# Score pieces of several heads in one PSUM bank, with one maximum instruction per bank

**Profiler page.** The page is one execution under the profiler, slowest core; times in us unless marked ns, Lnnn a source line. Parts: engine busy times, 40 slices in busy tenths (PEclk is TensorE's granted clock), DMA queues, the critical chain, the costliest instruction groups (busy, mean ns, idle before and its releaser), DMA issues. The chain is left out here.

```text
span 2681.4 us, 30177 instructions
## 1 busy us (share of the span) xinstructions
PE 2193.9 (82%) x10649; PEld 842.9 (31%) x10649; DVE 1505.3 (56%) x3298; ACT 1345.3 (50%) x1923; POOL 835.0 (31%) x909
## 2 busy tenths in 40 slices
PE   3799867678999886777998987767899998677789
PEld 1223332224433242222443234222343224322244
DVE  2564356676565255676655525667655544576642
ACT  1145437784234534787324454578523454367932
POOL 1012214552422212454331121355232112145534
PEclk9599876678999986668899989657799998775789
DMA  4200131102500023100420002210061002301012
GB/s 132 67 19 2 53 92 30 34 1 63 136 21 20 1 80 95 35 1 1 131 85 23 2 17 84 74 35 1 13 156 44 19 2 71 84 21 34 1 47 88
DMA packets 67847, 128.33 MB, mean 48 GB/s; under 512 B 11396, under 2 KB 24836, under 8 KB 63076
## 3 DMA queue, kind: packets, MB, share of 16 engines
q1 hardware_dynamic: 67696, 126.40, 17.0%
HBM read 109.99 MB, written 15.20 MB: 47 GB/s over the span
## 5 line engine op out<-in xcount | busy, mean ns | idle before, releaser
L1323 DVE TENSOR_REDUCE mx<-ps 128x1 f32<-128x512 f32 (+3 forms) x1248 | 639.2, 552 | 466.4 <-PE ps L663 356.2
L1069 ACT ACTIVATE pr<-ps 128x1024 f32<-128x1024 f32 (+3 forms) x672 | 515.4, 804 | 424.3 <-PE ps L733 422.1
L660 PE MATMUL ps<-kop,qop 72*128 72x512 bf16 (+6 forms) x1248 | 444.2, 378 | 134.8 <-DVE mx L1323 103.2
L733 PE MATMUL ps<-qop,kop 75*128 75x512 bf16 (+7 forms) x1344 | 405.6, 366 | 110.2 <-DVE wb L1383 41.9
L1610 POOL TENSOR_SCALAR_AFFINE_SELECT pr<-pr 128x512 f32<-128x512 f32 x224 | 146.2, 653 | 802.4 <-ACT pr L1069 801.6
L779 PE MATMUL ps<-pr,vt 128*32 128x512 f32 (+3 forms) x2688 | 346.8, 593 | 8.2 <-POOL pr L1610 7.1
L1130 ACT ACTIVATE pr<-ps 128x512 f32<-128x512 f32 x224 | 133.8, 597 | 344.9 <-PE ps L886 281.3
L660 PEld LDWEIGHTS ps<-kop,qop 72*128 72x128 bf16 (+1 forms) x1248 | 124.3, 102 | 529.8 <-DVE mx L1323 320.5
L733 PEld LDWEIGHTS ps<-qop,kop 75*128 75x128 bf16 (+1 forms) x1344 | 122.1, 105 | 342.8 <-ACT pr L1069 119.4
L896 PE MATMUL ps<-pr,w_down 128*128 128x512 f32 x384 | 197.8, 600 | 3.1 <-POOL pr L1601 3.1
L663 PE MATMUL ps<-maskqk,identb 128*128 128x128 bf16 x832 | 200.1, 248 | 0.0
(11 more groups left out here) (313 smaller groups left out, 3102.4 us busy)
## 6 DMA issues: line engine op xcount, KB each, us to landing
wb<-gates_scratch SPq DMA_DIRECT2D x192, 256.0 KB, 3.3
kop<-kparts_scratch SPq DMA_DIRECT2D x32, 576.0 KB
qop<-qparts_scratch SPq DMA_DIRECT2D x96, 192.0 KB
on<-hmax_scratch SPq DMA_DIRECT2D x8, 1024.0 KB, 5.6
kparts_scratch<-on SPq DMA_DIRECT2D x12, 256.0 KB, 2.9
qparts_scratch<-on SPq DMA_DIRECT2D x12, 256.0 KB, 4.5
qparts_scratch<-wb SPq DMA_DIRECT2D x12, 192.0 KB
kparts_scratch<-wb SPq DMA_DIRECT2D x12, 192.0 KB
```

Of the source, the lines that this page charges most:

```text
L660: mm = pe.matmul(o, qop[0:k, slot(l, u), j, qb * P:(qb + 1) * P], kop[0:k, slot(l, u), j, k0:k0 + wd], start=True, stop=not diag)
L733: mm = pe.matmul(o, kop[0:k, slot(l, u), 2 * pair + j, kb * P:(kb + 1) * P], qop[0:k, slot(l, u), 2 * pair + j, q0:q0 + wd], start=True, s ...
L1069: nc.scalar.activation(pr[:, g % 3, 2 * pair:2 * pair + 2, o0:o0 + wd], ps[:, bank:bank + 2, o0:o0 + wd], ACT.Exp).then_inc(a.exps, 1)
L1323: ins_ = nc.vector.tensor_reduce(mx[:, nth(l, u) % 2, j, qb, col % 2:col % 2 + 1], ps[:, bank, 0:wd], AX.X, ALU.max, negate=True)
```

**Old kernel.**

- time, median of 3 runs: 2677.94 us (2673.41 to 2679.08)
- the profiled execution: its span: 2681.4 us
- TensorE matmul busy: 2193.9 us, 82%, 10649 instructions
- VectorE busy: 1505.3 us, 56%, 3298 instructions
- ScalarE busy: 1345.3 us, 50%
- GpSimd busy: 835.0 us, 31%
- the maxima of the pieces (VectorE, line 1323): 1248 instructions, 639.2 us
- the matmuls of the pieces (line 660), their masks (line 663): 444.2 us, 200.1 us

**Reference program.**

```python
# layer 0
scores = jnp.einsum('bhqd,bhkd->bhqk', Q, K) + mask          # causal
attn = jax.nn.softmax(scores, axis=-1)
o = jnp.einsum('bhqk,bhkd->bhqd', attn, V)
...
# layer 1: 6 heads of plain attention, 4 hyperbolic ones, 6 cosine ones
outs.append(_sdpa(q[:, :N1], k[:, :N1], v[:, :N1], 1.0 / math.sqrt(HD)))
outs.append(_hyp_attn(q[:, N1:N1 + N2], k[:, N1:N1 + N2], v[:, N1:N1 + N2], curvature))
outs.append(_sdpa(qn, kn, v[:, N1 + N2:], math.sqrt(HD)))
```

**Change tried.** Pieces that are narrower than a bank are put side by side in one bank: four heads of a 128-column piece, two of a 256-column piece (in the unit with two heads, both), each head in its own columns. One reduction reads the bank and writes one maximum for each head. Pieces of 384 and of 512 columns stay alone. The number of matmuls, their shapes and those of the masks stay; the order within a unit is still by piece and then by head. A unit of four heads has 38 groups instead of 48 pieces, the one of two heads 20 instead of 24. The weights by which the pieces are spread over the positions are now those of the groups.

```diff
+def piece_groups(l, u, chunks):
+    groups = []
+    for p, (qb, _, wd, _) in enumerate(PIECES):
+        if qb // 4 in chunks:
+            heads = max_heads(l, u)
+            n = min(CH // wd, len(heads))
+            groups += [(u, j, n, p) for j in heads[::n]]
+    return groups
...
-        every = [("piece", (u, j, p)) for p in range(NP_) for j in max_heads(l, u) if PIECES[p][0] // 4 in chunks]
-        cost = [64 + PIECES[what[2]][2] for _, what in every]
+        every = [("piece", what) for what in piece_groups(l, u, chunks)]
+        cost = [64 + what[2] * PIECES[what[3]][2] for _, what in every]
...
-MAXIMA_AT = piece_place(4 * NP_ - 1) + 2
+MAXIMA_AT = piece_place(len(piece_groups(0, 0, BOTH)) - 1) + 2
...
-                        o = ps[:, bank, 0:wd]
...
-                        mm = pe.matmul(o, qop[0:k, slot(l, u), j, qb * P:(qb + 1) * P],
-                                       kop[0:k, slot(l, u), j, k0:k0 + wd], start=True, stop=not diag)
-                        if diag:
-                            mm = pe.matmul(o[:, wd - P:wd], identb[:], maskqk[:], start=False, stop=True)
+                        for j in range(j0, j0 + heads):
+                            o = ps[:, bank, (j - j0) * wd:(j - j0 + 1) * wd]
+                            mm = pe.matmul(o, qop[0:k, slot(l, u), j, qb * P:(qb + 1) * P],
+                                           kop[0:k, slot(l, u), j, k0:k0 + wd], start=True, stop=not diag)
+                            if diag:
+                                mm = pe.matmul(o[:, wd - P:wd], identb[:], maskqk[:], start=False, stop=True)
...
-                        ins_ = nc.vector.tensor_reduce(mx[:, nth(l, u) % 2, j, qb, col % 2:col % 2 + 1],
-                                                       ps[:, bank, 0:wd], AX.X, ALU.max, negate=True)
+                        ins_ = nc.vector.tensor_reduce(
+                            mx[:, nth(l, u) % 2, j0:j0 + heads, qb, col % 2],
+                            ps[:, bank, 0:heads * wd].rearrange("p (j n) -> p j n", j=heads), AX.X, ALU.max,
+                            negate=True)
```

More of the change, by code:

```diff
@@ L652, in side_job @@
                     if kind == "piece":
-                        u, j, p = what
+                        u, j0, heads, p = what
                         qb, k0, wd, _ = PIECES[p]
-                        if (j, p) == (0, 0):
+                        if (j0, p) == (0, 0):
                             pe.wait_ge(a.ops[u], OPS_HYP if is_hyp(l, u) else OPS)
                         k = K_HYP if is_hyp(l, u) else PAIRS
-                        o = ps[:, bank, 0:wd]
                         diag = k0 + wd == (qb + 1) * P
-                        mm = pe.matmul(o, qop[0:k, slot(l, u), j, qb * P:(qb + 1) * P],
-                                       kop[0:k, slot(l, u), j, k0:k0 + wd], start=True, stop=not diag)
-                        if diag:
-                            mm = pe.matmul(o[:, wd - P:wd], identb[:], maskqk[:], start=False, stop=True)
+                        for j in range(j0, j0 + heads):
[4 more added lines that the diff above has]
+                                mm = pe.matmul(o[:, wd - P:wd], identb[:], maskqk[:], start=False, stop=True)
                     elif kind == "max":
@@ L1248, in maxima @@
                     x2 = mx[:, n % 2]
-                    last = max(p for p in range(NP_) if PIECES[p][0] < hi)
-                    dve.wait_ge(a.side_out, max(count("piece", (u, j, last)) for j in max_heads(l, u)))
+                    dve.wait_ge(a.side_out, count("piece", piece_groups(l, u, chunks)[-1]))
                     if k < 4:
```

**Estimate beforehand.** The prediction took TensorE to bound the attention stages and counted its waits for reductions: 15 + 8 + 4 + 12 = 39 us, a third coming back, so about 26 us saved; 2652 us predicted, range 2628 to 2677.

**Effect.** The edit saved 2.7% of the run time.

| | before | after |
|---|---|---|
| time, median | 2675.68 us (4 runs, 2673.02 to 2679.08) | 2605.93 us (4 runs, 2597.55 to 2615.24) |
| the profiled execution: its span | 2681.4 us | 2613.4 us (its time 2615.24 us, the slowest of the four) |
| mean granted clock of TensorE over the span | 0.835 | 0.838; 0.847, 0.852, 0.847 in the other runs |
| TensorE matmul busy, its idle time (span less busy) | 2193.9 us, 487.5 us | 2153.7 us, 459.7 us |
| VectorE busy | 1505.3 us | 1480.0 us |

The ratio of after to before is 0.9725, 95% interval 0.9692 to 0.9758: the kernel is 2.75% faster, some 70 us, where 26 us were forecast and the range ended at 50 us. Times are medians, and the clock differs a little from run to run; what that does to a comparison is worked out behind the experiments.

The account below looks back on a forecast made before the run.

Parts of the forecast that it names:

- What bounds the kernel: In the attention stages TensorE is the bound, 36.66 of 40 us busy at the full granted clock, VectorE only 24.25.
- VectorE's 33 us saved: Reductions: 135 us of VectorE's go, about 102 us come in their place; the 33 us saved are off the path.
- the three expert loops that host a part of the pieces: Groups of the unit hosted in the expert loop save nothing, TensorE being 60.00 of 60 us busy there.
- From idle time to time: Whole kernel: the change touches no matmul, so it can take away only TensorE's idle time; reduction waits there are 103.2 us.
- 27 us were put on the waits in front of narrow pieces: Waits nearly vanish: 15 us before 256-column pieces, about 8 before 128-column ones, 4 before the hyperbolic unit's.
- The 8 us for the 128-column ones: In front of 128-column pieces, TensorE's waits for a reduction nearly vanish, which saves about 8 us.
- The 12 us put on room in the positions: With 38 jobs for 48, few stand back to back behind the value products: a sixth of 75 us of waits goes.
- A third to come back as other waits: Of the 39 us summed, a third returns as waits for the exponential or the values, leaving about 26 us.
- The way to the other side: Up to eight matmuls between score matmuls delay ScalarE's exponential some 1.5 us; the clock falls behind; about 2692 us.

**Why the direction was right and the size was not.**

**The main cause.** The kernel is 70 us faster, by an estimate 62 at one clock, because 256 handovers of a bank from TensorE to VectorE and back are gone; at each of them TensorE could be held. With the heads side by side in a bank and one handover for a group, but with every head's reduction put back, the kernel took 2610.36 us. With the same order of matmuls and the same reductions, but a bank and a handover for every head, it took 2701.27 us. The changed kernel takes 2605.93, the one before 2675.68. The twelve positions of one unit of layer 0, at the full clock in all of these, took 44.80 us before and 41.60 after, with ten handovers fewer; with the reductions put back 41.90, with the handovers put back as well 44.40.

**What bounds the kernel: right.** The forecast called TensorE the bound and took VectorE's 33 us saved for worth nothing as such. VectorE's maxima were busy for 27 us less (160 reductions came in the place of 416, not 152). With all reductions put back and the handovers left out, the ratio was 0.9768 for 0.9725, with intervals that overlap. "Worth nothing" is too strong: with all handovers kept, and the narrow reductions cut to 32 columns, which takes 61 us from VectorE, the kernel was 24 us faster, by an estimate 17 of them at one clock. Where TensorE was busy all the time, in the three expert loops that host a part of the pieces, nothing to speak of was gained, as forecast: 345.2 us for 346.2.

**From idle time to time: the step that failed.** The forecast reasoned that the change touches no matmul, so it can take away only TensorE's idle time, and summed what is shown of that in front of the pieces: 39 us, 26 of them net. As a forecast of idle time that came out: TensorE's idle time fell by 27.8 us. But the span fell by 68.0, and the other 40.2 us are TensorE's busy time, with the same 10649 matmuls; by the slope fitted between runs some 4 of them may be the clock's, 0.835 in the one trace and 0.838 in the other. The price of a wait isn't its idle time. A mask matmul is shown for 0.22 us, and the next one can start 0.06 us behind its start, so up to 0.16 us of each wait lie under the row of the matmul before. In the twelve positions at the full clock 1.82 of the 3.20 us were idle time: the time to be had was 1.8 times the idle time. The weight loads of the pieces, whose rows are short, showed more of it: their idle time ended by a reduction fell from 320.5 to 255.4 us. The Trainium skill, in "Perfetto Trace Analysis", section "Tensor Engine Instruction (MATMUL, LD_WEIGHTS)", says that TensorE's end time is worked out by the profiler, not observed; the trace agrees, with starts 0.06 us apart under rows of 0.22 us. By that, the sum should have been taken from start to start.

**The terms of the sum: near in total, not one by one.** 27 us were put on the waits in front of narrow pieces, which fell by 20.7, from 31.4 to 10.7. The 8 us for the 128-column ones were more than the 7.0 that were there; 4.4 of them went. The reason given, that a group of four narrow heads keeps TensorE at work for longer than the reduction of the other bank, doesn't hold at the full clock: such a group with its masks took 0.47 us (790.04 to 790.51 in the trace), a reduction of a full bank 0.69. The 12 us put on room in the positions, in front of wide pieces, were 13.5, from 72.0 to 58.5 us, and it is the new places that give them: with the new places and a handover for every head these waits were 54.2 us. But the places give no time by themselves, as four narrow pieces in a row, each with its own handover, wait more than before: that kernel was 1.0% slower.

**A third to come back as other waits: some 6 us did, not 13.** 13 of the 39 us were taken off for new waits for the exponential or the values. The waits for a reduction fell by 34.0 us and TensorE's idle time by 27.8, so some 6 us came back. The largest part is of the kind forecast, the wait for ScalarE before the hyperbolic score products: 41.3 us before, 48.2 after. ScalarE's own waits for the score products fell, from 422.1 to 388.9 us.

**The way to the other side: it didn't happen.** Up to eight matmuls between two score matmuls were to hold back ScalarE by some 1.5 us and lower the clock. Eight took 0.47 us at the full clock, and the mean clock rose, from about 0.840 to 0.846. By an estimate from the spread between runs that is 8 of the 70 us. The Trainium skill, in "TensorE: Matmul & The Clock Gate", section "A second HAM failure mode: psum-queue depth-cycling", says that short idle times between groups of matmuls that cycle through banks can make the clock go back and forth. The trace agrees in part: with all groups the second and third units' stretches of layer 0 are at 1.00 in every batch, and in the kernel before at 0.93 to 1.00. But with only the 256-column pieces grouped, the same unit's stretch had TensorE idle for 3.18 us and a clock of 0.89 in one batch, and 3.30 us and 1.00 in another.

**What stays open.** The number of handovers and how far TensorE may run ahead of VectorE weren't separated: with four heads side by side the two banks hold eight 128-column pieces where they held two, and every run that changed one changed the other. What the new places are worth once the narrow handovers are gone wasn't run either; the groups in the old places would show it. Which idle times tip the clock isn't settled: either half of the grouping by itself had a lower mean clock (0.830 and 0.827) than none (0.840) or both (0.846). And 0.23 to 0.30 us for a handover rests on a fitted slope; at the full clock it is 0.25 to 0.28 us, by one unit in one batch.

**What to carry to other kernels.**

Where TensorE and another engine hand two banks back and forth, count the handovers and price each from the start of one matmul to the start of the next, against the same pair where nothing is waited for; the idle column shows only a part, here 57% (1.82 of 3.20 us). Put several narrow results into one bank before handing it over, even if the other engine then does as much as before. Compare variants in a stretch that both run at the same granted clock, and treat the rest of a difference as the clock's until shown otherwise.

**What the runs showed of the hardware.**

- One reduction over a full bank costs the same whether it writes one, two or four maxima: 684, 688 and 690 ns. Short ones are dear for their size: 32 columns 189 ns, 128 columns 287, 256 columns 418.
- At the full clock a matmul of 128 columns is shown with 0.22 us, and the next one starts 0.06 us behind its start.
- In one execution, of the kernel with only the 256-column pieces grouped, the second unit of layer 0 took 43.70 us at a granted clock of 1.00 in the fourth batch and 47.90 us at 0.89 in the second, with the same matmuls.
- Where the pieces stand alone at a granted clock of 0.50, the first half of the hyperbolic unit's, 11 handovers for 16 brought the last piece's start from 8.27 to 7.50 us behind the first one's. The score products behind them started no earlier, 48.0 us for 47.0 behind the first piece, four batches together: a transfer (kop from kparts_scratch) ended TensorE's wait there in every batch.
